# A 128x128 stationary operand in every matmul of a message-passing kernel's loop

**Profiler page.** How to read it: one execution, slowest core, us unless ns; L and a number is a source line. 1 busy time by engine, 2 the same in 40 slices (tenths; PEclk the granted TensorE clock), 3 DMA queues, 4 the chain that set the end, 5 groups by cost and what they waited for, 6 DMA issues and landing times.

```text
span 996.3 us, 20776 instructions
## 1 busy us (share of the span) xinstructions
PE 924.5 (93%) x6980; PEld 611.5 (61%) x7089; DVE 581.1 (58%) x2461; ACT 150.1 (15%) x341; POOL 692.2 (69%) x714
## 2 busy tenths in 40 slices
PE   0489999999999999999999999999999999999997
PEld 0345666666666666666666666666666666666665
DVE  5845556556466465565565564654655655643565
ACT  2501111111111111111111111111111111111110
POOL 2577777777777777767767676676776677676770
PEclk9999999999999999999999999999999999999997
DMA  7432333332323323323222323233233233222220
GB/s 228 138 79 76 87 90 82 88 90 79 91 82 88 90 82 83 90 70 87 83 79 82 78 80 82 76 86 78 79 87 85 71 87 83 78 77 71 79 83 19
DMA packets 60633, 85.27 MB, mean 86 GB/s; under 512 B 13265, under 2 KB 48850, under 8 KB 60402
## 3 DMA queue, kind: packets, MB, share of 16 engines
q0 software_dynamic: 33120, 67.87, 24.8%
q1 hardware_dynamic: 15266, 9.99, 3.3%
q10 hardware_dynamic: 12144, 6.03, 2.8%
HBM read 79.85 MB, written 4.00 MB: 84 GB/s over the span
## 4 chain that ended last, share of the span: by engine, by line
PE 86%; issue 4%; POOL 4%; DVE 3%; DMA 3%; ACT 0%; POOLq 0%; SPq 0%; DVEq 0%; ACTq 0%
PE p_gather L1024 36%; PE acc L1015 21%; PE p_count L1004 12%; PE p_even L1071 5%; PE p_even L1037 4%; PE p_odd L1071 4%; POOL rows L440 3%; DMA x_sb<-in_x 1%; PE p_even L1059 1%; DMA rows<-h_table,src_T 1%; PE p_odd L1049 1%; DVE part L818 1%; POOL h L422 1%; DMA h_table<-h 0%; DVE onehot L738 0%
## 5 line engine op out<-in xcount | busy, mean ns | idle before, releaser
L440 POOL DMA_INDIRECT rows<-h_table,src_T x690 | 680.1, 986 | 257.8 <-issue 201.3
L1024 PE MATMUL p_gather<-h,picks 128*128 128x384 bf16 x2300 | 482.7, 328 | 0.0
L1015 PE MATMUL acc<-onehot,rows 128*128 128x128 bf16 x2070 | 249.5, 233 | 2.6 <-DMA rows<-h_table,src_T 2.6
L1024 PEld LDWEIGHTS p_gather<-h,picks 128*128 128x128 bf16 x2300 | 206.0, 101 | 67.5 <-DVE picks L746 0.7
L746 DVE TENSOR_SCALAR picks<-src_h,pick_id 128x512 bf16<-128x512 f16 x575 | 206.4, 364 | 16.8 <-PE p_gather L1024 16.8
L1004 PE MATMUL p_count<-onehot,one_col 128*32 128x128 bf16 x782 | 179.9, 230 | 22.3 <-issue 7.8
L738 DVE TENSOR_SCALAR onehot<-iota_w,rel_T 128x128 bf16<-128x128 bf16 x782 | 199.0, 264 | 1.2 <-DVE rel_T L729 0.7
L1004 PEld LDWEIGHTS p_count<-onehot,one_col 128*32 128x32 bf16 x782 | 72.6, 93 | 154.9 <-issue 71.7
L1015 PEld LDWEIGHTS acc<-onehot,rows 128*128 128x128 bf16 x2070 | 121.8, 99 | 49.4 <-issue 2.9
L756 DVE TENSOR_TENSOR sums<-sums,acc 128x128 f32<-128x128 f32 x130 | 37.3, 287 | 188.0 <-ACT sums L563 146.7
L572 ACT ACTIVATE rows_pe<-p_gather 128x384 bf16<-128x384 f32 x92 | 45.1, 490 | 458.1 <-PE p_gather L1024 458.1
(11 more groups left out here) (113 smaller groups left out, 306.4 us busy)
## 6 DMA issues: line engine op xcount, KB each, us to landing
rows<-h_table,src_T POOLq DMA_INDIRECT x690
src_b<-in_src ACTq DMA_DIRECT2D x23, 256.0 KB, 5.3
nty_row<-in_node_type SPq DMA_DIRECT2D x1, 1562.5 KB
out<-outb SPq DMA_DIRECT2D x24, 64.0 KB
h_table<-h SPq DMA_DIRECT2D x2, 672.0 KB
x_sb<-in_x SPq DMA_DIRECT2D x2, 448.0 KB, 9.9
h_table<-h SPq DMA_DIRECT2D x1, 576.0 KB
w_n<-in_L_gnn_W_node SPq DMA_DIRECT2D x1, 512.0 KB
```

What stands on the lines that cost most here:

```text
L440: return nc.gpsimd.indirect_dma_start(rows[:, slot].rearrange("p k d -> p (k d)"), None, table, bass.IndirectOffsetOnAxis(ap=idx, axis=0))
L1015: last = nc.tensor.matmul(w, lhsT=of[:, k], rhs=hot, start=False, stop=False, skip_group_check=True)
L1024: last = nc.tensor.matmul(p_rows, lhsT=picks[:, g % 2, j, q * P:(q + 1) * P], rhs=h3[:, j].rearrange("p k d -> p (k d)"), start=j == 0, st ...
```

**Timings so far.**

- time, median of 3: 999.4 us
- the profiled execution: time, span: 998.17 us, 996.3 us
- PE busy (matmuls): 924.5 us, 93%
- POOL busy: 692.2 us, 69%
- DVE busy / ACT busy: 581.1 us, 58% / 150.1 us, 15%
- PE, rows gathered by matmul, 128x384: x2300, 482.7 us, mean 328 ns
- PE, rows added into windows, 128x128: x2070, 249.5 us, mean 233 ns
- PE, count, 128 rows x 32 columns stationary: x782, 179.9 us, mean 230 ns
- PE, placing (64 rows stationary): 200 in all
- granted TensorE clock, 100 to 980 us: 1.00

**Task.**

```python
h = jnp.maximum(_layernorm(x, axis=-1), 0.0)
hW = jnp.einsum('nd,tdf->tnf', h, W_edge) + b_edge[:, None, :]
msg = hW[etypes, src]
seg = dst * T + etypes
counts = segment_sum(ones, seg, N * T)
agg = segment_sum(msg / counts[seg][:, None], dst, N)
hN = jnp.einsum('nd,tdf->tnf', h, W_node) + b_node[:, None, :]
out = x + relu(hN[ntypes, arange(N)] + agg)
```

**Patch.** The count matmul takes 128 columns of a wider `one_col` instead of 32, so that it writes all 128 rows of `p_count`, of which the tile's own row gets the count and the others get zeros added. Four successive groups take the rows 0, 32, 64 and 96; the bank holds one group at a time, and the first tile of a group waits for the copy of the group before it, no longer for the one before that. `place`, `counts_T`, `first_n`, `bias_l`, `bias_r` and `cnt_sb` are widened to 128 rows or columns, with zeros (or, for `first_n`, a number that matches nothing) in what is unused.

```diff
+    def row_of_group(c):
+        return c % (P // STEP) * STEP
...
-        one_col = sb("one_col", [P, 2 * STEP - 1], BF16)
+        one_col = sb("one_col", [P, 2 * P - 1], BF16)
-        iota_s = sb("iota_s", [2 * STEP, WIN_NODES, P], BF16)
-        place = sb("place", [2 * STEP, WIN_NODES, P], BF16)
-        counts_T = sb("counts_T", [2 * STEP, P], BF16)
+        iota_s = sb("iota_s", [P, WIN_NODES, P], BF16)
+        place = sb("place", [P, WIN_NODES, P], BF16)
+        counts_T = sb("counts_T", [P, P], BF16)
...
-        bias_r = sb("bias_r", [NBIAS, D], F32)
-        bias_l = sb("bias_l", [NBIAS, P], F32)
-        cnt_sb = sb("cnt_sb", [P, T], F32)
+        bias_r = sb("bias_r", [P, D], F32)
+        bias_l = sb("bias_l", [P, P], F32)
+        cnt_sb = sb("cnt_sb", [P, P], F32)
...
             def counts_out(c):
-                q = (c & 1) * STEP
+                q = row_of_group(c)
                 nc.scalar.activation(counts_T[q:q + STEP], p_count[q:q + STEP, 0:P], ACT.Copy).then_inc(s_ct, 1)
...
             nc.vector.memset(counts_T[:], 0.0)
+            nc.vector.memset(cnt_sb[:], 0.0)
+            nc.vector.memset(first_n[:], -4096.0)
...
             def firsts(b):
-                for c in (b - 1, b):
-                    q = (c & 1) * STEP
+                for c in (-1, 0) if b == 0 else (b,):
+                    q = row_of_group(c)
...
             def tile(t):
-                u = t - COUNT_OFF - STEP * c
+                u = row_of_group(c) + t - COUNT_OFF - STEP * c
...
-                if t == first_of_group(c) and c >= 1:
-                    pe.wait_ge(s_ct, c)
-                nc.tensor.matmul(p_count[(c & 1) * STEP:(c & 1) * STEP + STEP, 0:P],
-                                 lhsT=one_col[:, STEP - 1 - u:2 * STEP - 1 - u], rhs=hot,
+                if t == first_of_group(c) and c >= 0:
+                    pe.wait_ge(s_ct, c + 1)
+                nc.tensor.matmul(p_count[:, 0:P], lhsT=one_col[:, P - 1 - u:2 * P - 1 - u], rhs=hot,
                                  start=t == first_of_group(c), stop=t == end_of_group(c) - 1)
```

More of the change, by code:

```diff
@@ L59, in gnn_program @@
     BW = SPAN * T
-    NBIAS = 32 + NTY
     assert NB >= 5 and G_GROUPS >= 2
@@ L178, in gnn_program @@
         pace = sb("pace", [P, G], F32)
-        iota_s = sb("iota_s", [2 * STEP, WIN_NODES, P], BF16)
-        place = sb("place", [2 * STEP, WIN_NODES, P], BF16)
-        first_i = sb("first_i", [2 * STEP, NB + 1], I32)
-        first_n = sb("first_n", [2 * STEP, 1], F32)
-        counts_T = sb("counts_T", [2 * STEP, P], BF16)
+        iota_s = sb("iota_s", [P, WIN_NODES, P], BF16)
+        place = sb("place", [P, WIN_NODES, P], BF16)
+        first_i = sb("first_i", [P, NB + 1], I32)
+        first_n = sb("first_n", [P, 1], F32)
+        counts_T = sb("counts_T", [P, P], BF16)
         eps = sb("eps", [P, 1], F32)
@@ L237, in cntT_of @@
         def cntT_of(b):
-            return p_gather[0:T, P:2 * P] if isinstance(b, int) and b == LAST else p_odd[0:T, P:2 * P]
+            return p_gather[:, P:2 * P] if isinstance(b, int) and b == LAST else p_odd[:, P:2 * P]
         s_xin = [sem(f"s_xin{c}") for c in range(NCHUNK)]
@@ L361, in _ @@
                     lo, hi = first_of_group(c), end_of_group(c)
-                    q = (c & 1) * STEP + lo - (COUNT_OFF + STEP * c)
+                    q = row_of_group(c) + lo - (COUNT_OFF + STEP * c)
                     n = hi - lo - (1 if hi == NT and OVERLAP else 0)
@@ L413, in _ @@
             pool.wait_ge(s_const, N_CONST - 2)
-            nc.gpsimd.memset(one_col[:, STEP - 1:STEP], 1.0).then_inc(s_const, 1)
+            nc.gpsimd.memset(one_col[:, P - 1:P], 1.0).then_inc(s_const, 1)
             nc.gpsimd.memset(ones[:], 1.0).then_inc(s_const, 1)
@@ L787, in count_use @@
                 nc.vector.tensor_scalar(cnt1[:], cnt_of(b), 1.0, None, ALU.max).then_inc(s_cnt1, 1)
-                nc.vector.tensor_copy(cnt_sb[:], cnt_of(b)).then_inc(s_cntsb, 1)
+                nc.vector.tensor_copy(cnt_sb[:, 0:T], cnt_of(b)).then_inc(s_cntsb, 1)
                 dve.wait_ge(s_cnt1, b + 1)
@@ L800, in present @@
                 dve.wait_ge(s_cntT, b + 1)
-                nc.vector.tensor_scalar(bias_l[0:T], cntT_of(b), 1.0, None, ALU.min).then_inc(s_bias, 1)
+                nc.vector.tensor_scalar(bias_l[0:T], cntT_of(b)[0:T], 1.0, None, ALU.min).then_inc(s_bias, 1)
             def scaled(b, t):
```

**Estimate beforehand.** TensorE looked like the bound before the change, GpSimd after it. From 999.4 us only the 44.5 us of GpSimd's waits for slots could go, giving about 955 us, range 947 to 968.

**After the run.** Change in run time: -4.6%.

The changed kernel takes 954.06 us (median of 4, 947.43 to 955.12), the kernel before 999.1 us in the same comparison (997.63 to 999.53): a ratio of 0.9538, with a 95% interval of 0.9492 to 0.9583. It is 45 us faster. The profiled execution took 955.12 us, with a span of 953.4 us.

The account below looks back on a forecast made before the run.

Parts of the forecast that it names:

- TensorE drains at a change of shape: Around each 32-column count matmul TensorE empties; removing this was to save 0.2 us per tile, some 155 us over 782 tiles.
- The stall at each group: With a single count bank, 24 groups wait 0.5 to 0.8 us each for the previous group's copy, 12 to 20 us.
- TensorE alone would end 140 us sooner: On TensorE, without GpSimd's limit: some 155 us of drains saved, less 12 to 20 us of group stalls, about 140 us.
- GpSimd's gathers give the end: Gathers back to back from 42.8 us end at 929.6 instead of 974.1 us, so only 44.5 us can go.
- 2 to 3 us of waits for slots: On GpSimd, a few waits for slots that TensorE frees should stay in the heavier stretches, 2 to 3 us.
- The end behind the last gather: After GpSimd's last gather, 22 us of last tiles, products and store remain, of which 1 or 2 may be saved.
- The strongest rival, sequencing on TensorE: The 0.2 us per tile is register offsets and waits, so nothing is saved: about 1015 us; chance of slower 0.04.

**Why the prediction was right.**

**The main cause.** The drains around the narrow count matmul went, and TensorE could then have ended 124 us sooner: with half of the gathers left out in both kernels, so that GpSimd holds neither up, they took 997.4 and 873.5 us. Only 45 us of it came through (999.1 to 954.06), because the 690 gathers that GpSimd starts one after the other fill the time from 42.8 us to the last one's end at 932.6 us, in the changed kernel with 680.0 us of work and gaps of 0.30 us.

**TensorE drains at a change of shape, about 0.2 us per count matmul, 155 us over 782 tiles.** Right in kind and in the price of a tile, too large in the total by 24 us. From the last gather matmul's start to the first window add it went from 0.43 to 0.23 us, as was worked out. With the count matmul alone put back to 32 columns the kernel took 986.5 us, so 34 of the 45 us hang on this one matmul. Two traces in which TensorE is the bound put the total at (982.2 - 871.7 + 21.0) / 782 = 0.17 us per tile, 131 us: 982.2 us is the span with the count matmul alone put back, 871.7 that of the changed kernel with half of its gathers, 21.0 its stalls. Tile by tile, the same two traces show what was mis-sized, which is the number of tiles that pay: 678 of the 782 save 0.17 to 0.23 us each, 135.6 us in all, with gather matmuls ahead of the count or with others, and the other 104 save nothing on balance. At 71 of these TensorE stands idle beside its count matmul for something else in one of the traces, so that there was no drain to take away; why the other 33 save little stays open.

The Trainium skill, in "TensorEngine Tiling (Array Packing)", section "Key Properties", says that a change of the tiling mode drains TensorE. The trace of the kernel before agrees: its eight placing matmuls of 64 rows in a row have one gap of 0.32 us ahead of the first and none between them.

```profile
488.53 0.30 PEld L1049 LDWEIGHTS p_odd<-counts_T,place 64*128 64x128 bf16 x8 [0.32 <-issue]
```

**The wider placing, turn and bias.** They had no term of their own in the sum of 140 us. With only the count matmul put back, the kernel took 986.5 us against 997.1 us, so they are worth 10.7 us when TensorE is the bound. In the changed kernel it is not, and nothing of this shows in its time.

**The stall at each group.** Forecast at 12 to 20 us for 24 groups, it measured 21.0 us, just above: ScalarE's copy of gathered rows (0.49 us) stands ahead of its copy of the counts (0.27 us), and TensorE waits for both (0.96 us in the timeline). It costs nothing here: with that copy made five times as long the kernel took 955.1 us, and TensorE's waits for rows fell by 27.9 us as those for the copy grew by 28.8.

**TensorE alone would end 140 us sooner.** It is 124 us, by the two kernels with half of the gathers: the 155 us were 131, the wider placing, turn and bias, which the sum left out, add some 13 by the spans of single executions (995.6 us for the kernel before with half of its gathers, 982.2 us with the count matmul alone put back; 10.7 us by medians), and the stalls take 21. These misses of 24 us too much and 13 too little partly cancel, and none of them reaches the forecast time, as GpSimd sets the end.

**GpSimd's gathers give the end.** This step carried the number, and it held. With the gathers back to back the last one was to end at 929.6 us, and 2 to 3 us of waits for slots were to stay; it ended at 932.6, and the idle time before gathers beyond the first one's and beyond 0.30 us each is 216.5 - 6.7 - 206.7 = 3.1 us. The forecast of 955 us met 954.06; that it did so within 1 us is luck, as the four executions lie between 947.43 and 955.12 us.

**The end behind the last gather.** It was 22 us, of which 1 or 2 were to be saved; it is 953.4 - 932.6 = 20.8 us.

**The strongest rival, sequencing on TensorE.** If the 0.2 us had been the time for register offsets and waits, which every tile keeps, the change would have given 1015 us. The changed kernel with the count matmul alone put back to 32 columns has the same instructions and register work per tile and lost 34 of the 45 us, which rules it out.

**What to carry to other kernels.**

Before a faster stage is priced, look for the engine that is next: its busy time plus the gap that it has before every instruction even when nobody holds it up. GpSimd at 69% busy looked free here, but with 0.30 us ahead of each gather it had only 44 us to give, and that was the gain, whatever TensorE saved. A small matmul of another shape among full-size ones can cost more than its columns show, as its neighbours overlap less with it: here 0.20 us at most tiles, 0.09 ahead of it and 0.11 behind. Filling it up with zeros is worth a try where the matmul engine is the bound. A stall that this brings is free as long as another engine stays the bound: here TensorE stood 21.0 us for the copies, and 49.8 us with the copy made five times as long, at the same time within the spread.

**What the runs showed of the hardware that had not been expected.**

TensorE's granted clock fell in the changed kernel, where it waits for rows. The stretches near its end, in the columns stretch, length, busy time (and instructions) of PE, PEld, DVE, ACT and POOL, granted clock (1.00 is 2.4 GHz), DMA share and GB/s:

```profile
860.00:880.00 20.00, 15.74 (x133) 12.58 (x135) 11.42 (x49) 1.45 (x5) 15.23 (x16) 0.92 0.30 83
880.00:890.00 10.00, 5.97 (x54) 4.06 (x53) 2.92 (x15) 1.16 (x3) 7.57 (x8) 0.84 0.31 82
890.00:900.00 10.00, 7.22 (x39) 4.71 (x41) 2.10 (x10) 0.77 (x2) 7.57 (x8) 0.50 0.29 79
900.00:910.00 10.00, 8.69 (x49) 6.68 (x48) 4.73 (x19) 0.49 (x1) 7.57 (x8) 0.50 0.31 80
910.00:920.00 10.00, 7.13 (x58) 5.18 (x56) 6.79 (x29) 0.98 (x2) 7.74 (x8) 0.95 0.29 79
920.00:930.00 10.00, 6.67 (x51) 5.17 (x52) 2.98 (x15) 0.82 (x3) 7.58 (x8) 0.73 0.33 87
```

The tiles after number 736 have no gather matmuls between them, and TensorE was busy for 6.0 us of the ten from 880 us on. Behind that it ran at 0.50, which is 1.2 GHz, for 20 us, rose to 0.95 after being 8.7 us busy of ten, and fell again, to 0.73, from 920 us on. Shorter falls lie earlier: from 100 to 400 us the clock was 0.97 to 0.98, where the kernel before has 1.00. Over the whole span it was 0.969, against 0.998 in the changed kernel with half of the gathers, where TensorE is the bound. The Trainium skill's "TensorE: Matmul & The Clock Gate", section "What's actually happening", says that the throttled state is the default and that activity releases the throttle. The rise behind the busiest of these stretches agrees; that throttled is the default is not seen in this trace, whose clock reads 1.00 over the first 25 us, in which TensorE does nothing. The lower clock costs little here, since GpSimd makes its 8 gathers in each ten us of these stretches and the time behind the last gather did not grow (20.8 against 22 us).

The times of the changed kernel lie further apart than those of the kernel before, 947.43 to 955.12 us against 997.63 to 999.53 us. The changed kernel with the longer copy of the counts spreads likewise (949.63 to 960.01 us), while with the count matmul alone put back, where TensorE is the bound, four executions lie between 983.98 and 987.1 us. The traces at hand don't say why; the gathers' busy time alone differs by 6 us between the profiled executions of two kernels that make the same gathers (680.0 us in the changed kernel, 674.1 us with the count matmul alone put back).
